# Swapping two ScalarE copies in the even steps of a windowed-attention block

## The diff under test

In even steps ScalarE runs `back_high` ahead of `queries_keys_high`; before, it ran it behind. Odd steps have that order already. No operation is added or left out.

```diff
                         by_token(t)
                     run(WEIGH, out_by_channel)
                     run(SCORE, max_rows)
-                    run(QK, queries_keys_high)
                     if turns(t.step(BACK)):
                         back_high(t)
+                    run(QK, queries_keys_high)
                     run(RESULT[0], scaled, 0)
                     run(RESULT[1], scaled, 1)
```

## The computation

```python
f = roll(ln(x.transpose(0, 2, 3, 1), g1, b1), (-3, -3))
q, k, v = split(window_partition(f) @ w_qkv + b_qkv)        # 12 heads of 8
attn = softmax(q @ k.T * 8 ** -0.5 + mask)                  # 49 x 49 per window and head
f = x + roll(window_reverse((attn @ v) @ w_proj + b_proj), (3, 3))
m = gelu(ln(f, g2, b2) @ w_fc1 + b_fc1) @ w_fc2 + b_fc2
out = f + m
```

## Where the time went without the edit

| | |
|---|---|
| median of 3 runs (lowest to highest) | 2875.02 us (2874.71 to 2877.26) |
| the profiled execution: own time, span | 2881.17 us, 2879.4 us |
| granted TensorE clock, mean | 0.994 |
| TensorE (PE) busy | 2719.4 us, 94% |
| VectorE (DVE) busy | 2398.4 us, 83% |
| ScalarE (ACT) busy | 2128.1 us, 74% |
| GpSimd (POOL) busy | 1847.1 us, 64% |
| DMA queue that carries the kernel's data, share of 16 engines | 47.1% |
| chain of waits that ended last, by engine | PE 77%, DVE 8%, ACT 8%, issue 6% |

### Its profile

The page is one execution under the profiler, slowest core; times in us unless marked ns, Lnnn a source line. Parts: engine busy times, 40 slices in busy tenths (PEclk is TensorE's granted clock), DMA queues, the critical chain, the costliest instruction groups (busy, mean ns, idle before and its releaser), DMA issues.

```text
span 2879.4 us, 138054 instructions
## 1 busy us (share of the span) xinstructions
PE 2719.4 (94%) x55491; PEld 2243.8 (78%) x55491; DVE 2398.4 (83%) x6634; ACT 2128.1 (74%) x3464; POOL 1847.1 (64%) x2344
## 2 busy tenths in 40 slices
PE   4899999999999999999999999999999999999997
PEld 2787787878878878788788888788777877878875
DVE  7888888888888888888888888888888888888884
ACT  2677777777777777777777777777777777777774
POOL 3466666666666666666666666666666666666665
PEclk9999999999999999999999999999999999999998
DMA  2545545545545544454554554554545455455441
GB/s 73 135 123 132 130 125 129 131 127 131 130 127 132 129 126 127 128 134 126 129 132 124 130 134 124 130 131 125 129 124 131 125 131 133 123 130 134 123 117 29
DMA packets 414852, 358.88 MB, mean 125 GB/s; under 512 B 63646, under 2 KB 414176, under 8 KB 414204
## 3 DMA queue, kind: packets, MB, share of 16 engines
q1 hardware_dynamic: 414220, 350.04, 47.1%
HBM read 193.29 MB, written 154.14 MB: 121 GB/s over the span
## 4 chain that ended last, share of the span: by engine, by line
PE 77%; DVE 8%; ACT 8%; issue 6%; POOL 1%; SPq 0%; DMA 0%; POOLq 0%; DVEq 0%
PE psum L530 18%; PE psum L512 11%; PE psum L438 9%; PE psum L494 8%; PE psum L570 7%; PE psum L555 6%; PE psum L448 5%; DVE xfl L891 4%; ACT probs L719 4%; ACT xfh L731 4%; PE psum L608 3%; PE psum L618 3%; PE psum L456 3%; PE psum L473 2%; PE psum L597 1%
## 5 line engine op out<-in xcount | busy, mean ns | idle before, releaser
L719 ACT ACTIVATE probs<-psum 113x784 f32<-113x784 f32 x768 | 633.2, 824 | 348.6 <-PE psum L512 345.5
L856 DVE TENSOR_REDUCE nmax<-psum 113x16 f32<-113x784 f32 x768 | 743.4, 968 | 69.9 <-PE psum L494 69.8
L530 PE MATMUL psum<-vbd,probs 128*49 128x18 f32 x24576 | 643.8, 197 | 11.6 <-issue 11.4
L530 PEld LDWEIGHTS psum<-vbd,probs 128*49 128x49 f32 x24576 | 633.0, 126 | 15.2 <-issue 14.8
L399 POOL TENSOR_SCALAR ve<-mv 112x7 f32<-112x7 f32 (+1 forms) x264 | 65.9, 250 | 890.6 <-PE psum L570 649.6
L512 PE MATMUL psum<-qbd,kst 128*49 128x196 f16 x6144 | 404.9, 250 | 81.6 <-DVE xfl L891 70.7
L494 PE MATMUL psum<-kbd,qst 128*49 128x196 f16 x6144 | 403.1, 250 | 7.4 <-DVE nmax L856 4.9
L406 POOL TENSOR_TENSOR rs<-ve,half 112x7 f32<-112x7 f32 (+1 forms) x264 | 394.4, 1494 | 0.0
L411 POOL TENSOR_TENSOR xn<-xn,rs 112x672 f32<-112x672 f32 (+1 forms) x264 | 343.0, 1299 | 73.9 <-POOL rs L406 73.9
L891 DVE TENSOR_TENSOR xfl<-psum,xfh 96x784 f16<-96x784 f32 (+1 forms) x264 | 252.9, 958 | 160.7 <-ACT xfh L731 159.5
L880 DVE BATCH_NORM_STATS2 st<-tok 112x6 f32<-112x96 f32 x1824 | 318.3, 246 | 59.2 <-ACT tok L726 45.0
(11 more groups left out here) (102 smaller groups left out, 6069.1 us busy)
## 6 DMA issues: line engine op xcount, KB each, us to landing
stack_pages<-nat SPq DMA_DIRECT2D x256, 294.0 KB, 3.0
kst<-stack_pages SPq DMA_DIRECT2D x256, 220.5 KB
qbd<-stack_pages SPq DMA_DIRECT2D x1024, 55.1 KB
stack_pages<-nat SPq DMA_DIRECT2D x256, 147.0 KB, 2.1
xr<-in_x_dram SPq DMA_DIRECT2D x224, 147.0 KB, 2.7
out_dram<-yr SPq DMA_DIRECT2D x224, 147.0 KB, 2.1
qst<-stack_pages SPq DMA_DIRECT2D x256, 73.5 KB
kbd<-stack_pages SPq DMA_DIRECT2D x1024, 18.4 KB
```

Of the source, the lines that this page charges most:

```text
L530: last = nc.tensor.matmul(dst[:, :, h, :], probs[:, b.c % 2, h // 4, p, h % 4 * L:(h % 4 + 1) * L], vbd[:, b.c % 4, p * NH + h, :, :], sta ...
L719: nc.scalar.activation(probs[0:PR, b.c % 2, u, :, :].rearrange("j (g q) k -> j g (q k)", g=2), wide_bank()[0:PR, LEFT:LEFT + 8 * SPAN].rea ...
L856: nc.vector.tensor_reduce(dst, psum[0:PR, A:A + 2, 0:2 * CH].rearrange("i g (q h j) -> i g q h j", q=2, j=L), axis=AX.X, op=ALU.max, negat ...
```

## Expected

TensorE was taken to bound the kernel (busy 94%, 77% of the chain of waits). 128 x 0.28 = 36 us, taken as 37, off 2875 us gave 2838 us, range 2825 to 2856 us.

## On the chip

The kernel needs nearly the same time, 0.44% less.

| | before | after |
|---|---|---|
| median, lowest to highest | 2875.35 us (2874.71 to 2877.26, 5 runs) | 2862.74 us (2862.44 to 2863.74, 5 runs) |
| after / before | | 0.9956 (0.9941 to 0.9971) |
| profiled execution: own time, span | 2881.17, 2879.4 us | 2863.74, 2861.9 us |
| VectorE (DVE) busy | 2398.4 us, 83% | 2427.8 us, 85% |
| TensorE (PE) busy | 2719.4 us | 2724.4 us |

The kernel is 12.6 us faster; 37 us were forecast. VectorE does the same instructions as before, yet it is busy 29 us longer.

The account below looks back on a forecast made before the run.

Parts of the forecast that it names:

- The wait: TensorE, once per pair of steps, waits for VectorE's low part of the tokens to reuse banks: 70.7 us over 128 times.
- The local gain: VectorE's low part of the tokens, and TensorE's L512 with it, starts 0.28 us earlier in each pair of steps.
- the passing on: Odd step: the second exponential, waiting 0.51 us for TensorE, can move up, and what follows moves too; 128 x 0.28 = 36 us.
- a hold on ScalarE: Odd step: the first exponential is held by ScalarE's own scaling, but the second waits 0.51 us for TensorE.
- The pair that the forecast was read from: One pair of steps in the earlier profile, with the maxima's row done at 1413.09; its 0.28 us was multiplied by 128.
- The rival: Odd step truly waits for the low part of queries and keys: copy's delay costs 10 us, 2885 us; slower 0.03.

## Looking back

### Why the prediction was wrong

**The wait was there and it went.** The forecast said that TensorE waits 70.7 us in total for VectorE's low part of the tokens, and that ScalarE can make the high part in time that it idles. Both are right: the wait fell to 7.3 us, and the high part now starts while ScalarE would have idled.

**The local gain was sized slightly low.** It was put at 0.28 us a pair of steps, the time that VectorE idled between the residual and the low part. The low part and TensorE's next matmuls moved by 0.36 to 0.37 us, as the low part starts 0.08 us before the residual's recorded end. Over 128 pairs 0.37 us would be 47 us.

**The step that failed was the passing on.** The forecast said that the gain passes on, since "what follows hangs on TensorE and VectorE, which both move". It looked for a hold on ScalarE and left out GpSimd. The main cause of the small outcome: 2.6 us behind the low part's end, after the low part of queries and keys and the next maxima, VectorE adds the residual to the result (three additions of two operands in SBUF, L920), and the first of them cannot end before GpSimd's last multiplication of the normalisation, L411, which also reads SBUF, has ended. L411 hangs on the statistics of the even step and did not move. So the addition started 0.37 us earlier and lasted 1000 instead of 633 ns, the maxima behind it did not move (7.20 us from the start of the maxima's row before, 7.21 after), and TensorE's scores waited for them: ahead of L494 its matmuls idled 25.0 us for the maxima, against 4.9 before, and its weight loads, which overlap them, 50.5 against 9.9. The typical pair of steps lasts 21.57 us with the swap and 21.58 us without.

Four runs show it. With the swap and L411 cut to five of its seven groups of tokens in even steps, 0.32 us shorter, the kernel took 2829.7 us, 33 us less than with the swap alone. The same cut without the swap gave 2870.3 us against 2876.1 us, so it isn't the cut but its meeting with the swap: with the shorter multiplication in both, the swap is worth 40.6 us, about what the forecast had. With the swap and L411 whole but started 0.3 us earlier, as the power ahead of it was cut, the kernel took 2830.3 us, so that its end decides. With the swap and one of seven groups it took 2822.3 us, and the addition fell to 501 ns. In each run with the swap in which the two still met, the addition of a typical pair ended 0.36 or 0.37 us behind L411.

**Why 12.6 us came through nonetheless.** Of the 128 pairs the 114 of the steady part were measured. In the kernel before, 84 of them already had the scores start within 0.12 us of the maxima's end: TensorE's own path and the held path tied there. In the other 30 TensorE's own path was the later one. In 27 of the 114 pairs the matmuls ahead of the scores (L512) came over 0.1 us late, and there the gain could be used: the mean length of such pairs, 27 before and 31 after, fell from 22.10 to 21.77 us, which is some 8 of the 12 us that the measured pairs gained. The pair that the forecast was read from was one of them, with TensorE idle for 0.19 us ("issue") within its weighted sums (L530):

```profile
1420.03 0.96 DVE L856 TENSOR_REDUCE nmax<-psum 113x16 f32<-113x784 f32 x1
...
1420.76 0.41 PE L530 MATMUL psum<-vbd,probs 128*49 128x18 f32 x11 [0.19 <-issue]
...
1421.36 0.55 PE L494 MATMUL psum<-kbd,qst 128*49 128x196 f16 x8
```

There the scores (L494) follow the end of the maxima (L856, 1420.03 + 0.96) by 0.37 us; in a typical pair they follow it by 0.06 us (1355.56 against 1354.54 + 0.96). What makes TensorE stall in those pairs was not tested.

**The rival did not occur.** The forecast's way to a slower kernel was VectorE's low part of queries and keys waiting for their later copy. That wait is 1.0 us in the whole trace after. The copy was to end 0.08 us later, but in a typical pair it ended when it had before, 1.82 us from the start of the maxima's row.

**What could have been read before.** The trace of the kernel before had the sign in it: the same 96x343 addition took 502 ns (median) in `result(0)` and 639 ns in `result(1)`, and in all 114 measured pairs the latter ended 0.37 to 0.38 us behind L411. The Trainium skill, page "SBUF — State Buffer", section "Who interferes with whom", says that a VectorE instruction with two SBUF inputs contends with a GpSimd instruction that reads SBUF, since "its second input comes through the shared read interface", and that the later one is blocked until the first is done. For L411 and for GpSimd's copy L378, which held the addition to 752 ns in the run with the shorter L411 and without the swap, this case's traces agree: 501 ns unheld, 633 to 1000 ns held in the typical pairs, with its end 0.36 to 0.37 us behind that of the GpSimd instruction.

### What to carry to other kernels

Follow a gain past the wait that it removes, on all engines, until something that it doesn't move comes up; here that was GpSimd, which no semaphore tied to the addition that it held. Look on every engine for instructions of one shape with two durations, and for what runs on the other engine during the long ones: a hold doesn't stand in the view of waits, it makes an instruction longer while its start moves. And take the pair of steps from which a sum is read from the typical ones: repeat it over some pairs, or a step that stalls elsewhere shows slack that the others don't have.

### What the runs showed of the hardware

A held VectorE addition starts on record at its usual time and ends 0.36 to 0.37 us behind the end of the GpSimd instruction that holds it, whether that is a multiplication (L411) or a copy (L378). The hold also works the other way: GpSimd's copy L378 over 96x343 elements takes 0.49 us by itself and 0.79 us where it follows L411 while VectorE's held addition is still running.

Not every GpSimd instruction holds. With the swap, GpSimd's power over 112x7 elements (L406) ran from 1341.83 to 1343.34 us and reads SBUF, and VectorE's first addition of `result(0)` started within it:

```profile
1341.83 1.51 POOL L406 TENSOR_TENSOR rs<-ve,half 112x7 f32<-112x7 f32 x1
...
1342.53 0.50 DVE L920 TENSOR_TENSOR yr<-ys,xf 96x343 f32<-96x343 f32 x1
```
```profile
L920 DVE TENSOR_TENSOR yr<-ys,xf x1: 504/504/504, 1342.5 to 1342.5; 96x343 f32<-96x343 f32 x1
```

It took 504 ns, about the 501 ns of the addition that no multiplication held. In that trace 126 such additions began during the power, and none took over 512 ns. The Trainium skill's page "SBUF — State Buffer", section "Who interferes with whom", has the one that issues first keep the shared ports for its whole instruction; that was not borne out for the power, and the measurement decides.
